# A ViT tower on one core: embedding and folded projection as f16 halves, the down bias inside the 64-row unit, matmul shapes padded to the whole array

## The diff under test

The embedding, the folded projection and the output of the linear attention use f16 halves in place of f32. ScalarE makes the high halves and GpSimd the low ones of patches and gelu(q); for the projected k-v the low half is VectorE's. The down bias had four f32 matmuls of its own per pair; the gates and a row of ones now sit in rows 64 to 80 of the 64-row unit's hidden tile, and the biases in the same rows of its down weights, with the shared bias among them (its add on GpSimd goes). Matmuls that used 64, 16 or 12 output columns of the array, or 64 rows of it, are widened. The pair's token columns are packed to 394. Semaphores, tile declarations and the list of steps change with it: the list is in another order throughout.

```diff
+FT = 2 * SEQ
 LIVE = (TR, SEQ - TR)
 EXPERTS, INNER, GROUPS = 16, 96, 4
+GATE_ROWS = EXPERTS + 1
...
-    DN/8 b.XT3 b.MT HL a.OT/0 a.OT/1 SPLIT/12 RT a.EM ROUTE/0 a.EM_END b.S2/0 DN/9 b.S2/1 b.S2/2 DN/10
...
+    b.S2/2 b.S2/3 U/0 DN/12 b.S2/4 b.S2/5 G/1 SPLIT/0 a.XT2 ROUTE/2 b.PV/0 b.PV/2 a.N1 b.PV/1 ROUTE/3
+    U/1 a.KV/0 CT b.OT/0 CB/0 CB/1 CB/2 b.OT/1 a.XT G/2 DN/13 a.XT/1 a.KV/1 b.LN2S a.Q/0 a.Q/1 a.Q/2 U/2
+    b.EM a.K/0 SPLIT/1 a.XS b.LN2A b.EM_END G/3 DN/0 a.K/1 a.K/2 a.LQ CB/3 SPLIT/2 U/3 a.V a.KVT b.MEAN
...
+            def low_of_patches(i, a, k):
+                pool.drain()
+                pool.wait_ge(sem["patch_high"][a], nth("patch_high", i))
+                nc.gpsimd.tensor_tensor(x16[a][:, 1, :, :], xin[a][:, :, :], x16[a][:, 0, :, :], ALU.subtract
+                                        ).then_inc(sem["patch_low"][a], 1)
+
+            def low_of_gelu_q(i, a, k):
+                pool.drain()
+                pool.wait_ge(sem["gelu_q"][a], nth("gelu_q", i, 1))
+                nc.gpsimd.tensor_tensor(gq16[a][:, 2, :], gq[a][:, 0, :], gq16[a][:, 0, :], ALU.subtract
+                                        ).then_inc(sem["gq_low"][a], 1)
...
-            def residual2(i, a, k):
-                pool.drain()
-
-                if later(i):
-                    pool.wait_ge(pair_sem["result"], nth("result", i - 1, 1))
-                nc.gpsimd.tensor_tensor(hs[:, a, :, :], h2[a][:, :, :],
-                                        sbd_sb[:, :].unsqueeze(1).to_broadcast([TR, 2, C]), ALU.add
-                                        ).then_inc(sem["h2_biased"][a], 1)
...
+                nc.scalar.activation(gq[a][:, :, :], b[:, 0:2 * TC].rearrange("p (x n) -> p x n", x=2), ACT.Gelu
+                                     ).then_inc(sem["gelu_q"][a], 1)
+                act.wait_ge(sem["gelu_q"][a], nth("gelu_q", i))
+                nc.scalar.activation(gq16[a][:, 0:2, :], gq[a][:, :, :], ACT.Copy).then_inc(sem["gelu_q"][a], 1)
...
+            def proj_high(i, a, k):
+                act.wait_ge(sem["GW"][a], nth("GW", i))
+                if later(i):
+                    act.wait_ge(sem["Y"][a], nth("Y", i - 1))
+                nc.scalar.activation(gw[a][:, 0, :, :], ring_bank(("GW", a, 0))[:, 0:2 * C].rearrange(
+                    "p (x c) -> p x c", x=2), ACT.Copy).then_inc(sem["proj_high"][a], 1)
+
+            def high_of_patches(i, a, k):
+                act.wait_ge(loaded[a], 16 * (i + 1))
+                if later(i):
+                    act.wait_ge(sem["EM"][a], nth("EM", i - 1))
+                nc.scalar.activation(x16[a][:, 0, :, :], xin[a][:, :, :], ACT.Copy).then_inc(sem["patch_high"][a], 1)
...
+            def gate_rows(j, a, k):
+                act.wait_ge(pair_sem["gates_turned"], nth("gates_turned", j))
+                if later(j):
+                    act.wait_ge(pair_sem["DN"], nth("DN", j - 1, GATE_UNIT - HID_SLOTS + UNITS))
+                nc.scalar.activation(hid[64:64 + GATE_ROWS, GATE_UNIT, 0, 0:FT], ct[64:64 + GATE_ROWS, 0:FT], ACT.Copy
+                                     ).then_inc(pair_sem["gate_rows"], 1)
...
+            bias = gbd_sb[64:64 + GATE_ROWS, :]
+            link(nc.vector.tensor_copy(wd_high[64:64 + GATE_ROWS, UNITS - 1, :], bias))
+            link(nc.vector.tensor_tensor(wd_low[64:64 + GATE_ROWS, UNITS - 1, :], bias, wd_high[64:64 + GATE_ROWS, UNITS - 1, :],
...
-                b = ring_bank(("GW", a, 0))
-                dve.wait_ge(sem["GW"][a], nth("GW", i))
-                nc.vector.tensor_copy(gw[a][:, 0, :], b[:, 0:C]).then_inc(sem["kv_proj"][a], 1)
-                nc.vector.tensor_copy(gw[a][0:64, 1, :], b[0:64, C:2 * C]).then_inc(sem["kv_proj"][a], 1)
+                dve.wait_ge(sem["proj_high"][a], nth("proj_high", i))
+                nc.vector.tensor_tensor(gw[a][:, 1, :, :], ring_bank(("GW", a, 0))[:, 0:2 * C].rearrange(
+                    "p (x c) -> p x c", x=2), gw[a][:, 0, :, :], ALU.subtract).then_inc(sem["kv_proj"][a], 1)
...
-                    pe.wait_ge(loaded[a], 16 * (i + 1))
+                    pe.wait_ge(sem["patch_low"][a], nth("patch_low", i))
                     if ring_wait(step, i):
                         pe.wait_ge(ring_reader(step, i), ring_count(step, i))
                 for c in range(CIN):
-                    last = mm(ring_bank(step)[0:TR, t * C:(t + 1) * C], xin[a][:, c, t * TR:(t + 1) * TR],
-                              wp_sb[:, c, :], start=c == 0, stop=c == CIN - 1)
+                    dst = ring_bank(step)[0:TR, t * C:(t + 1) * C]
+                    high, low = (x16[a][:, x, c, t * TR:(t + 1) * TR] for x in range(2))
+                    mm(dst, high, wp_high[:, c, :], start=c == 0, stop=False)
+                    mm(dst, high, wp_low[:, c, :], start=False, stop=False)
+                    last = mm(dst, low, wp_high[:, c, :], start=False, stop=c == CIN - 1)
...
-                    last = nc.tensor.transpose(ring_bank(step)[0:HEADS, 0:TR].bitcast(F16)[:, t * TR:(t + 1) * TR],
+                    last = nc.tensor.transpose(ring_bank(step)[0:HEAD_ROWS + HEADS, 0:TR].bitcast(F16)[:, t * TR:(t + 1) * TR],
...
-                for n, (lo, m) in enumerate(((0, 128), (128, 64))):
-                    last = dense(ring_bank(step)[0:m, n * TC:(n + 1) * TC],
-                                 lambda blk, w, row: w[:, (IN_L0, IN_L1)[row] + lo:(IN_L0, IN_L1)[row] + lo + m],
-                                 lambda blk, w, row: xt2[a][:, blk, :])
+                dense(ring_bank(step)[:, 0:TC],
+                      lambda blk, w, row: w[:, (IN_L0, IN_L1)[row]:(IN_L0, IN_L1)[row] + 128],
+                      lambda blk, w, row: xt2[a][:, blk, :])
+                last = dense(ring_bank(step)[:, TC:2 * TC],
+                             lambda blk, w, row: wq_twice[:, 0 if w is w_high else 1, row, :],
...
-                        n = LIVE[t]
-                        last = mm(ring_bank(step)[0:m, lo:lo + m], kv[a][0:n, t, C + lo:C + lo + m],
-                                  kv[a][0:n, t, lo:lo + m], start=t == 0, stop=t == 1)
+                        n, first = LIVE[t], 2 * C * t + lo
+                        last = mm(ring_bank(step)[:, lo:lo + m], kv[a][0:n, first + C:first + C + 128],
+                                  kv[a][0:n, first:first + m], start=t == 0, stop=t == 1)
...
-                mm(ring_bank(step)[0:128, 0:C], gkvm[a][:, 0:128], wproj_sb[:, 0, :], start=True, stop=True)
-                mm(ring_bank(step)[0:64, C:2 * C], gkvm[a][0:64, 128:192], wproj_sb[0:64, 1, :],
-                   start=True, stop=True).then_inc(sem["GW"][a], 1)
+                for b in range(2):
+                    dst = ring_bank(step)[:, b * C:(b + 1) * C]
+                    high, low = (gkv16[a][:, x, 128 * b:128 * b + 128] for x in range(2))
+                    mm(dst, high, wproj_high[:, b, :], start=True, stop=False)
+                    mm(dst, high, wproj_low[:, b, :], start=False, stop=False)
+                    last = mm(dst, low, wproj_high[:, b, :], start=False, stop=True)
...
-                    mm(ring_bank(step)[0:TR, t * C:(t + 1) * C], gq[a][:, 0, t * TR:(t + 1) * TR], gw[a][:, 0, :],
-                       start=True, stop=False)
-                    last = mm(ring_bank(step)[0:TR, t * C:(t + 1) * C], gq[a][0:64, 1, t * TR:(t + 1) * TR],
-                              gw[a][0:64, 1, :], start=False, stop=True)
+                    dst = ring_bank(step)[0:TR, t * C:(t + 1) * C]
+                    high, both_of_1, low = (gq16[a][:, x, t * TR:(t + 1) * TR] for x in range(3))
+                    mm(dst, high, gw[a][:, 0, 0, :], start=True, stop=False)
+                    mm(dst, high, gw[a][:, 1, 0, :], start=False, stop=False)
+                    mm(dst, low, gw[a][:, 0, 0, :], start=False, stop=False)
+                    mm(dst, both_of_1, gw[a][:, 0, 1, :], start=False, stop=False)
+                    last = mm(dst, both_of_1, gw[a][:, 1, 1, :], start=False, stop=True)
...
-                    last = nc.tensor.transpose(ring_bank(step)[0:EXPERTS, q * TR:(q + 1) * TR], gates[:, q, :],
-                                               ident32[0:TR, 0:TR])
+                    n = LIVE[q % 2]
+                    last = nc.tensor.transpose(ring_bank(step)[0:64 + GATE_ROWS, column(q):column(q) + n],
+                                               gates[0:n, q, :], ident32[0:n, 0:n])
...
-                n = UNIT_ROWS[m]
                 lo = col + 128 * m
-                return dense(dst[0:n, 0:PT],
-                             lambda blk, w, row: w[:, (IN_UP0, IN_UP1)[row] + lo:(IN_UP0, IN_UP1)[row] + lo + n],
-                             lambda blk, w, row: xp[:, blk, :])
+                return dense(dst[:, 0:FT],
+                             lambda blk, w, row: w[:, (IN_UP0, IN_UP1)[row] + lo:(IN_UP0, IN_UP1)[row] + lo + 128],
+                             lambda blk, w, row: xp[:, blk, 0:FT])
...
-                if u == 0:
```

(72 more changed lines are left out.)

153 lines of the change are left out of this document (87 added, 66 removed).

## What the kernel has to compute

```python
tokens = einsum('npi,di->npd', patches, W_map) + b_map          # 196 patches x 768 -> 192, plus class token
x = (tokens - mean) / sqrt(var + eps) * ln_w + ln_b             # mean, var over a whole image
h = tokens + softmax_attention(x, 12 heads of 16)
# linear attention
q, k, v = layernorm(h) @ w_qkv
kv = gelu(k^T v * SCALE)                                        # per head 16x16
h = h + (gelu(q) @ kv) @ w_proj + b_proj
# mixture of experts: 16 experts of 96, top 4 of 16 within 2 of 4 groups, 192 shared columns
c = one_hot(idx) * w                                            # 16 gates per token
hid = silu(x @ gWg + gbg) * (x @ gWu + gbu)
moe = sum over e of c_e * (hid_e @ gWd_e + gbd_e)
h = h + moe + shared(x) + sbd
```

## Baseline

| what | value |
|---|---|
| median of three runs | 5636.51 us (5621.75 to 5637.31) |
| profiled execution, its own time | 5633.53 us |
| span of that profile | 5631.8 us |
| TensorE (PE) busy | 5512.4 us, 98% |
| weight loads (PEld) busy | 3856.6 us, 68% |
| VectorE (DVE) busy | 4401.6 us, 78% |
| ScalarE (ACT) busy | 3068.0 us, 54% |
| GpSimd (POOL) busy | 2147.7 us, 38% |
| granted TensorE clock, mean | 0.989 of full |
| chain that ended last | PE 95% |
| longest wait of PE | 67.4 us, once, for the first patches |

### Profiler output for the unedited kernel

The page is one execution under the profiler, slowest core; times in us unless marked ns, Lnnn a source line. Parts: engine busy times, 40 slices in busy tenths (PEclk is TensorE's granted clock), DMA queues, the critical chain, the costliest instruction groups (busy, mean ns, idle before and its releaser), DMA issues.

```text
span 5631.8 us, 138850 instructions
## 1 busy us (share of the span) xinstructions
PE 5512.4 (98%) x50432; PEld 3856.6 (68%) x50432; DVE 4401.6 (78%) x9960; ACT 3068.0 (54%) x6209; POOL 2147.7 (38%) x3099
## 2 busy tenths in 40 slices
PE   3999999999999999999999999999999999999999
PEld 2676676677676676666766776776667667667766
DVE  4687777777878877777777778787778787788786
ACT  1555555555555555555555555555555555555553
POOL 0343343433433433333434334334334334344343
PEclk8899999999999999999999999999999999999999
DMA  2111111111111111111111111111111111111111
GB/s 80 32 53 45 50 53 41 54 52 42 54 51 41 56 48 42 53 43 52 53 41 54 52 42 54 52 41 51 47 46 53 45 50 53 41 54 52 42 46 43
DMA packets 240546, 274.92 MB, mean 49 GB/s; under 512 B 33162, under 2 KB 232708, under 8 KB 239620
## 3 DMA queue, kind: packets, MB, share of 16 engines
q1 hardware_dynamic: 239876, 266.04, 16.1%
HBM read 244.01 MB, written 21.30 MB: 47 GB/s over the span
## 4 chain that ended last, share of the span: by engine, by line
PE 95%; DMA 1%; DVE 1%; issue 0%; ACT 0%; SPq 0%; POOLq 0%; DVEq 0%; POOL 0%
PE bank_u L1065 14%; PE bank_g L1065 14%; PE ring L1076 9%; PE ring L1065 7%; PE bank_d L1330 7%; PE ring L1188 5%; PE bank_d L1331 5%; PE bank_d L1332 5%; PE ring L1172 4%; PE ring L1146 4%; PE ring L1097 3%; PE ring L1118 2%; PE ring L1264 2%; PE bank_d L1328 2%; PE ring L1242 2%; PE ring L1262 2%
## 5 line engine op out<-in xcount | busy, mean ns | idle before, releaser
L583 POOL TENSOR_TENSOR hid<-ga,hid 128x400 f16<-128x400 f32 (+1 forms) x896 | 855.3, 955 | 856.7 <-ACT hid L733 729.9
L649 ACT ACTIVATE probs<-ring 100x800 f32<-100x800 f32 x768 | 634.4, 835 | 644.1 <-PE ring L1172 643.3
L840 DVE TENSOR_REDUCE mx<-ring 100x4 f16<-100x788 f32 x768 | 746.0, 979 | 266.1 <-PE ring L1146 257.9
L1330 PE MATMUL bank_d<-wd_high,hid 128*100 128x192 f16 (+1 forms) x3584 | 911.6, 254 | 0.0
L1332 PE MATMUL bank_d<-wd_high,hid 128*100 128x192 f16 (+1 forms) x3584 | 881.2, 246 | 0.0
L1331 PE MATMUL bank_d<-wd_low,hid 128*100 128x192 f16 (+1 forms) x3584 | 881.1, 246 | 0.0
L721 ACT ACTIVATE th<-bank_g,half_gbias 128x400 f32<-128x400 f32 (+1 forms) x896 | 531.0, 593 | 430.9 <-PE bank_g L1065 421.5
L1065 PE MATMUL bank_g<-xp,w_high 128*128 128x400 f16 (+1 forms) x2688 | 754.4, 335 | 10.3 <-DVE ga L1010 9.5
L1065 PE MATMUL bank_u<-xp,w_high 128*128 128x400 f16 (+1 forms) x2688 | 757.3, 336 | 0.3
L1033 DVE SCALAR_TENSOR_TENSOR ga<-th,ga 128x400 f32<-128x400 f32 (+1 forms) x896 | 640.2, 715 | 30.9
L1076 PE MATMUL ring<-wp_sb,xin 128*100 128x192 f32 x3072 | 542.4, 330 | 67.4 <-DMA xin<-in_x 67.4
(11 more groups left out here) (175 smaller groups left out, 10721.1 us busy)
## 6 DMA issues: line engine op xcount, KB each, us to landing
xin<-in_x SPq DMA_DIRECT2D x128, 600.0 KB, 4.4
cs<-gates_turned SPq DMA_DIRECT2D x512, 150.0 KB, 2.8
cs<-gates_turned SPq DMA_DIRECT2D x512, 100.0 KB, 3.2
cs<-gates_turned SPq DMA_DIRECT2D x512, 50.0 KB, 2.6
out<-res SPq DMA_DIRECT2D x64, 300.0 KB
qs<-mxt SPq DMA_DIRECT2D x256, 2.3 KB
probs<-in_w_split SPq DMA_DIRECT2D x1, 1728.0 KB, 7.6
gates_turned<-ct SPq DMA_DIRECT2D x64, 25.0 KB, 1.5
```

Of the source, the lines that this page charges most:

```text
L583: nc.gpsimd.tensor_tensor(hid[0:n, u % HID_SLOTS, 1, :], ub[u % 2][0:n, :], hid[0:n, u % HID_SLOTS, 0, :], ALU.subtract).then_inc(pair_sem ...
L649: nc.scalar.activation(probs[0:TR, 2 * j:2 * j + 2, :, :].rearrange("p h t n -> p h (t n)"), ring_both(("S2", a, j))[0:TR, :, 0:2 * TC], A ...
L840: nc.vector.tensor_reduce(mx[a][:, :, 2 * j:2 * j + 2].rearrange("p t y -> p y t"), ring_both(("S1", a, j))[0:TR, :, 0:2 * TC].rearrange(" ...
L1330: mm(dst, high, wd_high[0:n, m, :], start=False, stop=False)
```

## Measured

Run time went down by 11.0%.

The changed kernel takes 5012.47 us (median, 5011.70 to 5015.18), the kernel before on the same chips 5629.13 us; the ratio is 0.8905 (95% interval 0.8888 to 0.8923). The profiled execution of the changed kernel has a span of 5011.1 us at a mean granted clock of 0.992.

What follows compares the result with a forecast made beforehand. TensorE, busy 98%, was taken as the bound: 9.4 us a pair saved, 600 us over 64 pairs, put its end near 5035; with 60 us for waits and 10 for the start, 5,105 us, 8 times in 10 between 5,025 and 5,200.

Steps and rivals of the forecast that it cites:

- TensorE sets the time: Whole kernel: TensorE, busy 98% of the span, bounds it; what leaves TensorE leaves the time if the other engines keep up.
- The saving per pair, 9.4 us: TensorE: all removed work together, 9.4 us per pair of images, 600 us over 64 pairs.
- The embedding: Embedding tiles: 18 f16 matmuls at 1.48 us replace six f32 products at 1.95; four tiles save 1.9 us a pair.
- the fold: Folded projection: half as many f32 products as the linear output, an estimated 0.8 us a pair saved.
- The bias: Down products: four bias products and the small loss behind each go, 2.5 us a pair saved.
- The output: Linear attention's output: ten f16 matmuls, about 0.85 us, replace 1.99 us an image; two save 2.3 us.
- the changes of tile: TensorE entering and leaving small shapes: about fourteen such changes go, an estimated 1.6 us a pair.
- the six columns saved: Gate and up products: six of 400 columns in 140 matmuls of 0.167 us, 0.35 us a pair saved.
- 60 us allowed for new waits: TensorE: some products will wait for VectorE or the new halves, 60 us allowed in all.
- strongest way to a slower kernel: Longer ScalarE and GpSimd handoffs and tight VectorE stall TensorE over 9.4 us a pair, near 5,670 us; slower: chance 0.03.
- Shares of the other engines: Busy shares after the change: VectorE about 86%, ScalarE near 70%, GpSimd near 55%.
- The ends: Kernel's start: 10 us allowed for a longer start.

## Looking back

### Why the prediction was right in its direction and too cautious in its size

It forecast 5,105 us, 5,025 to 5,200, and the kernel took 5012.5 us, below the range.

**The main cause of the gain is less TensorE time per pair of images, 85.75 us down to 75.67, kept nearly free of waits by the new list of steps.** TensorE was busy 98% before and 97% after. Put back one at a time in the changed kernel, the f32 embedding cost 112 us, the f32 fold and output 145 us, three narrow shapes 46 us, and the bias products' own 2.69 us a pair 172 us (317 us with the lower clock that they brought there). The new list alone in the kernel before gave 74 us. That is 549 us; the linear queries' full width and same-tile neighbours (0.42 us a pair, 27 us) and the shorter gate and up products (0.52, less 0.14 that the run of the narrow shapes has already, 24 us) make 600. The time fell by 617 us although the kernel's start and end grew by 24, of which 15 came with the new list and so stand within its 74; some 626 us are to be explained. An estimated 14 of the missing 26 are clock that the kernel before lost in four of its rounds. The last two terms of the 600 are read from the two traces and were not run alone, and the terms are differences of medians from several chips, on which the kernel before ran 5629 to 5642 us.

**TensorE sets the time, so what leaves it leaves the span: right.** VectorE, at 87%, does not share the limit: 1.91 us a pair of embedding put back lengthened a round of the list (one pair) by 1.79, 1.74 us of fold and output by 2.31.

**The saving per pair, 9.4 us: too small, 10.08 measured.** The embedding was put at 1.9 us (2.02 measured) and the fold at 0.8 (0.84). The bias was put at 2.5 us; with the neighbours of the 64-row unit the down products shrank by 2.84. The output was put at 2.3 us and gave 1.67: its ten f16 matmuls take 0.82 us an image, as forecast (0.85), but behind them TensorE enters a smaller tile for both images (0.96 and 1.27 us in all), and for one of them waits 0.29 us for the exponentials. The mis-sized term is the changes of tile between neighbouring matmuls (from the full array to a product of 64 or fewer rows or output columns and back, above all), put at fourteen, 1.6 us, beside those of the products named: the list was not read. With the six columns saved, 0.35 us, the forecast had 1.95 us a pair here, and what is left of the 10.08 is 2.71. Gone round, the changes fall from 80 to 38 a pair. Put back, the bias products bring eight and the f32 output with its half of 64 rows five; that leaves up to 29 in place of fourteen, though each costs nearer 0.07 us than the 0.11 of the forecast. Nine of the 42 go by the order of the steps, on products that did not change; attention, k-v and the other same products shrank by 1.3 us a pair, part of it clock. The sum had nothing for that, and with the old products the new order took 1.39 us off a round.

The Trainium skill, "TensorEngine Tiling (Array Packing)", Key Properties, states that changing the tiling mode drains TensorE. The gaps of this case fit that: 0.26 us in place of 0.17 behind an up or gate matmul, and 0.07 us for each of the ten changes that came back with the three narrow shapes.

**60 us allowed for new waits: too much, 16 measured.** TensorE stood idle 8.73 us of 2,000 in the changed kernel and 2.17 before, so new waits cost about 0.25 us a pair, 16 us. These two steps, the changes of tile and the waits, took the time out of the range. Of the 93 us between 5,105 and 5,012, the products and their neighbours gave 56 (10.33 us a pair without the waits, 9.45 forecast), the waits 44, and the kernel before, 7 us faster than the 5636.5 us that the sum began from, 7; the ends took 14 back. Either of the two alone would have left the time above 5,025.

The risk of waits was real, only not in this list: with the old list the changed kernel took 5651.6, 5971.4 or 5274.6 us, by where three new steps were put. The forecast's strongest way to a slower kernel, longer handoffs stalling a fixed order by over 9.4 us a pair, is what those runs show (10.0 us a pair in the first). The new list has the split of the patches about half a round ahead of their products. A reordered list is part of the change, and should have been read as the answer to that risk. With the old list, how much is the order and how much the placing of the three steps stays open.

**Shares of the other engines: right.** VectorE 87% (86 forecast), ScalarE 66% (70), GpSimd 54% (55). The ends, the span less 64 rounds, grew by 24 us, 10 forecast. The first wait, as the first patches are split on two engines before the first matmul, grew by 12; the new list in the kernel before lengthened the ends by 15.

### What to carry to other kernels

Where TensorE is full and works a fixed list, add up its time per round from the starts of matmuls, not from record lengths, and count how often neighbours in the list differ in tile, since products of one size can be regrouped or padded at no cost in columns. When work is moved to other engines, give each new handoff its place in every in-order queue, the DMA queue's too: one list with three placements gave 5275, 5652 and 5971 us. If the diff reorders the list, read the order as a term of its own.

### What the runs showed of the hardware

A busy TensorE can lose its clock. With the down bias in f32 products of its own again (17 rows, next to f16 down products of 64 rows; 5329.7 us) the granted clock fell to 0.50 (1.2 GHz) in nearly every round, with no idle time before it, and stayed there while full 128x128 matmuls ran 0.32 us apart in place of 0.17, until it was back at 2.4 GHz some 7 us on. The kernel before did the same four times once its start was over (from 0.22 ms on), each time within 0.6 us of the start of one of its f32 bias products, which have 16 rows and stand between down products of 128 rows. In its timeline of PE the clock falls at 2457:

```profile
2456.33 0.56 PE L1328 MATMUL bank_d<-gbd_sb,ct 16*100 16x192 f32 x2
2456.83 0.28 PE L1330 MATMUL bank_d<-wd_high,hid 128*100 128x192 f16 x1
...
2460.60 0.54 PE L1065 MATMUL bank_u<-xp,w_high 128*128 128x400 f16 x1
2460.93 0.54 PE L1065 MATMUL bank_u<-xp,w_low 128*128 128x400 f16 x1
```

The changed kernel, without such products, kept the full clock from 0.21 to 4.97 ms. Why it fell nearly every round with the one kind of neighbours and four times with the other was not run apart: rows, neighbours and place in the list all differ. The Trainium skill, "TensorE: Matmul & The Clock Gate", What's actually happening, states that the clock is given by how busy the array has been of late and has the levels 1.2 and 2.4 GHz; the trace agrees on both levels, and the stretch before these falls held products of few rows and no idle time.

An f32 matmul's cost depends on its shape and its neighbours. In runs of full shape it took 0.33 us (1.95 us for six), beside other tiles 0.50, and the fold's, put back at full width, 0.35; three f16 matmuls take 0.25 us. So of the 0.84 us a pair that the fold gained, 0.44 came with the full width (1.84 to 1.40) and 0.40 with the f16 halves (1.40 to 1.00). For the output the two were not run apart.
